# A second home for every other hidden block of the FFN in the row ends of a Macaron layer

## What was changed

In the row ends, odd hidden blocks get tiles of their own: `hf_row` for the GELU, laid over attention's `decay` and `qt`, and `h_hi_row` and `h_lo_row`, laid over the normed rows `xnw`. GELU of block c and the split of block c then wait for block c - 2 and O(c - 2). DVE's order changes with it: the split of block 1 stands behind A1's addition in place of behind O0, the splits of blocks 2 and 3 at O0 and O1 in place of O1 and O2 (each ahead of that step's `z_split`), and `xt_split` of block 2 ahead of A1's addition, that of block 3 ahead of the split of block 2. The orders of PE and ACT stay.

```diff
+HID = 2
...
+        with ExitStack() as region:
+            h_hi_row = sb("h_hi_row", [P, TOPK, S], F32R, into=region)
+            h_lo_row = sb("h_lo_row", [P, TOPK, S], F32R, into=region)
         xnw = sb("xnw", [P, NT * D])
...
+        with ExitStack() as region:
+            hf_row = sb("hf_row", [P, TOPK, S], into=region)
         decay = sb("decay", [P, S])
         qt = sb("qt", [P, S])
...
+        hid_row = (hf_row, h_hi_row, h_lo_row)
...
-        def hid_bufs(f):
-            return 2 if is_late(f) or is_first(f) else 1
-
         def hid_set(f, c):
-            return hid1 if hid_bufs(f) == 2 and c % 2 else hid0
+            if c % 2 == 0:
+                return hid0
+            return hid1 if is_first(f) or is_late(f) else hid_row
...
-                        act.wait_ge(s_hl, H_JOBS * f + TOPK * (c - hid_bufs(f)) + k + 1)
+                        act.wait_ge(s_hl, H_JOBS * f + TOPK * (c - HID) + k + 1)
...
-                elif c >= hid_bufs(f):
-                    act.wait_ge(s_ob, job_ffn(f, f"O{c - hid_bufs(f)}") + 1)
+                elif c >= HID:
+                    act.wait_ge(s_ob, job_ffn(f, f"O{c - HID}") + 1)
...
                     if name[0] == "O":
-                        if n < KC - 1:
-                            split_hidden(b + 1, n + 1, job)
                         if n == 0:
                             xt_split(b + 1, 3)
+                        if n + HID < KC:
+                            split_hidden(b + 1, n + HID, job)
                         z_split(b + 1, n, bank)
...
                     elif n < NT - 1:
-                        out_add(n, job, bank, x1, x1p)
-                        if n == 0:
-                            split_hidden(b + 1, 0, None)
                         if n == 1:
                             xt_split(b + 1, 2)
+                        out_add(n, job, bank, x1, x1p)
+                        if n < HID:
+                            split_hidden(b + 1, n, None)
```

## What the kernel has to compute

```python
x = x + 0.5 * ffn(layernorm(x)); x = x + attn(layernorm(x)); x = x + 0.5 * ffn(layernorm(x))

# ffn: per row, two of eight experts, each applied to the 16 heads of 32 features
h = gelu(einsum('bhsd,bkfd->bkhsf', xh, w1[top_idx]) + b1[top_idx])
o = einsum('bkhsf,bkdf->bkhsd', h, w2[top_idx]) + b2[top_idx]
o = (o * gate).sum(axis=1)
return (x + o) @ w3.T + b3

# attn
q, k, v, a, g = split(x @ w_in.T, 5)      # q RMS-normed, k = tanh, a = clipped sigmoid
mem = scan over chunks of 64 (cumprod of a, cumsum of k * v / prefix)
return (sigmoid(g) * (q * mem) + (1 - sigmoid(g)) * v) @ w_out.T
```

## Where the time went without the edit

| | |
|---|---|
| time, median of 3 runs | 561.6 us (561.58 to 561.8) |
| span of the profiled execution | 559.4 us |
| PE busy | 501.6 us (90%) |
| DVE busy | 398.1 us (71%) |
| ACT busy | 236.4 us (42%) |
| POOL busy | 135.6 us (24%) |
| first row end from A0 into W0, 135.0 to 158.3 us: PE, DVE, ACT busy | 22.19, 18.47, 14.95 us of 23.30 |
| the same stretch of the second row end, 234 to 257 us | 21.93, 17.35, 13.54 us of 23.00 |

### Profiler output for the unedited kernel

The page is one execution under the profiler, slowest core; times in us unless marked ns, Lnnn a source line. Parts: engine busy times, 40 slices in busy tenths (PEclk is TensorE's granted clock), DMA queues, the critical chain, the costliest instruction groups (busy, mean ns, idle before and its releaser), DMA issues.

```text
span 559.4 us, 9029 instructions
## 1 busy us (share of the span) xinstructions
PE 501.6 (90%) x3372; PEld 358.1 (64%) x3372; DVE 398.1 (71%) x752; ACT 236.4 (42%) x399; POOL 135.6 (24%) x141
## 2 busy tenths in 40 slices
PE   0547999999999999999999999999999838999997
PEld 0534776567686666768666676866667725677776
DVE  4879877986864785786478578648885756888742
ACT  0236654424715332471533347142343437666540
POOL 5140114254012224401222440133332220021220
PEclk9796999999999999999999999999999978999999
DMA  8996004000002000010200000035545042013112
GB/s 338 409 372 256 1 18 153 2 0 1 37 20 94 2 0 2 0 39 20 94 0 0 0 0 37 19 131 196 190 180 200 29 152 76 21 60 110 57 39 94
DMA packets 15939, 48.21 MB, mean 86 GB/s; under 512 B 1184, under 2 KB 1184, under 8 KB 14368
## 3 DMA queue, kind: packets, MB, share of 16 engines
q1 hardware_dynamic: 15904, 47.73, 22.8%
HBM read 39.34 MB, written 8.39 MB: 85 GB/s over the span
## 4 chain that ended last, share of the span: by engine, by line
PE 75%; DVE 7%; issue 6%; SPq 3%; POOL 3%; DMA 3%; ACT 3%; DVEq 0%; POOLq 0%; ACTq 0%
PE bank L738 11%; PE bank L739 11%; PE bank L743 11%; PE bank L414 10%; PE bank L416 9%; PE bank L415 9%; DMA route_w<-in_switch_w 3%; SPq L440 2%; POOL rs L1148 2%; PE bank L573 2%; PE bank L591 2%; PE bank L542 2%; PE bank L649 1%; PE bank L685 1%; PE bank L674 1%
## 5 line engine op out<-in xcount | busy, mean ns | idle before, releaser
L738 PE MATMUL bank<-xh,win_hi 128*128 128x512 f32 x300 | 133.7, 446 | 0.0
L739 PE MATMUL bank<-xl,win_hi 128*128 128x512 f32 x300 | 118.0, 393 | 0.0
L743 PE MATMUL bank<-xbf,win_lo 128*128 128x512 bf16 x312 | 85.2, 382 | 0.0
L1148 POOL TENSOR_TENSOR rs<-ms,neg_half 128x16 f32<-128x16 f32 x16 | 49.9, 3117 | 144.1 <-ACT ms L957 144.1
L738 PEld LDWEIGHTS bank<-xh,win_hi 128*128 128x128 f32 x300 | 56.4, 188 | 21.0 <-issue 3.2
L739 PEld LDWEIGHTS bank<-xl,win_hi 128*128 128x128 f32 x300 | 56.5, 188 | 11.1
L1135 POOL TENSOR_TENSOR xa<-xa,tables 128x512 f32<-128x512 f32 x28 | 36.8, 1331 | 67.7 <-DVE x L1375 50.2
L414 PE MATMUL bank<-w_hi,z_hi 128*128 128x512 f32 x128 | 51.8, 405 | 0.3 <-DVE z_lo L1368 0.3
L416 PE MATMUL bank<-w_hi,z_lo 128*128 128x512 f32 x128 | 50.1, 391 | 0.0
L415 PE MATMUL bank<-w_lo,z_hi 128*128 128x512 f32 x128 | 50.1, 391 | 0.0
L743 PEld LDWEIGHTS bank<-xbf,win_lo 128*128 128x128 bf16 x312 | 25.5, 98 | 35.5 <-issue 21.2
(11 more groups left out here) (198 smaller groups left out, 1017.2 us busy)
## 6 DMA issues: line engine op xcount, KB each, us to landing
raw<-in_w_in SPq DMA_DIRECT2D x4, 1280.0 KB, 11.1
route_w<-in_switch_w SPq DMA_DIRECT2D x4, 1280.0 KB, 5.3
route_w<-in_switch_w SPq DMA_DIRECT2D x9, 512.0 KB, 14.7
xa<-in_x SPq DMA_DIRECT2D x4, 1024.0 KB, 5.6
route_w<-in_switch_w SPq DMA_DIRECT2D x2, 2048.0 KB, 15.6
out<-x SPq DMA_DIRECT2D x16, 256.0 KB, 2.0
x_dram<-x1p SPq DMA_DIRECT2D x12, 256.0 KB, 2.1
xa<-x_dram SPq DMA_DIRECT2D x3, 1024.0 KB, 5.7
```

The source lines that it names most:

```text
L738: pe.matmul(bank[:], win_hi[:, c, r, k, :], xh[:, k, :], start=(k == 0), stop=False)
L739: pe.matmul(bank[:], win_hi[:, c, r, k, :], xl[:, k, :], start=False, stop=False)
L743: mm = pe.matmul(bank[:], win_lo[:, c, r, k, :], xbf[:, k, :], start=False, stop=(k == KC - 1))
L1148: pool.tensor_tensor(rs[:], ms[:], neg_half[:], ALU.pow).then_inc(s_rs, 1)
```

## A guess before measuring

PE was taken to set the row ends' time, stopping only for low parts supplied by a full DVE. Three row ends at 0.6 us each give 1.8 us, so 559.9 us was expected, between 558.6 and 561.2.

## On the chip

Change in run time: -0.32%.

The changed kernel takes 560.18 us (median of 9 runs, 560.05 to 560.66), the kernel before 561.71 us beside it (561.21 to 562.97). The ratio is 0.9968 with a 95% interval of 0.9957 to 0.9978: faster by 0.32%, that is by 1.8 us (1.2 to 2.4). The ratio is taken over all the runs; the two medians alone are 1.53 us apart.

The account below looks back on a forecast made before the run.

Parts of the forecast that it names:

- the second home is worth only what DVE's order gains: Row ends, ahead of O1 and O2: DVE works without a gap, so removed waits gain only what its new order gains.
- the home by itself is worth nothing, since DVE has no gap: Row ends, between the waits ahead of O1 and O2: DVE is full, so removing waits without reordering gains nothing.
- `z_lo` of block 0 is the piece that counts: Ahead of O2: moving its 0.70 us behind the split starts O2 0.6 us earlier, limited by hidden 3's 0.23 us on PE.
- The sum, 3 x 0.6 = 1.8 us: All three row ends: each gains 0.6 us at O2, together 1.8 us.
- PE loses about 1 us in each row end to the low parts of the hidden blocks: Row ends: PE, otherwise busy nearly throughout, stops 3.0 us in 8 waits over the whole kernel, about 1 us each.
- O1 starts where it did, less 0.1 us at most: Ahead of O1: only two pieces swap order, so O1 stays at 147.76 us, less 0.1 us at most.
- the gain would be kept behind O2: Behind O2: A2 covers block 3's split and W0 to W3 run at PE's pace, so the 0.6 us stays.
- the rival that later `z_lo` and A2's addition would hold up W0 or W1: At W0 or W1: waits for DVE's delayed pieces cancel O2's gain, giving 561.6 us; no separate chance stated.

## Looking back

### Why the prediction was right

The kernel became faster by 0.32%, to 560.18 us, and 559.9 us was forecast. The main cause: in the three row ends DVE is PE's supplier, its pieces follow one another from A0's addition to O2, and block 2's low part, for which O2 waits, comes sooner because `z_lo` of block 0 (the low part of the experts' output, needed only by the product with w3) went behind it and the second home lets it start before O1 has ended. Measured from the first matmul of hidden 0 to the first of A2, the row ends went from 11.21, 11.09 and 11.08 us to 10.54, 10.55 and 10.55 us, 1.74 us together. The mechanism was right; that the sum came out so near is in part luck, since one term was too large and another was left out.

- **That the second home is worth only what DVE's order gains** was right for three quarters of the gain. With the second home and DVE's old order, the row ends lost 0.45 us of the 1.74 and the kernel took 561.67 us against 562.18 for the kernel before; with the new order and one home they lost 0.01 us (561.89 us against 562.18). These two times do not differ from the kernel before beyond their noise; the steps in the traces do. Each half meets the other's limit: without the order the copy of block 2 stands behind `z_lo`, without the home DVE sits idle for 0.54 us (in the second row end) until O1 has been multiplied.
- **That the home by itself is worth nothing, since DVE has no gap,** is the part that failed: it gave 0.45 us. The copy of block 1 had waited for the end of O0, and without that it begins 0.16, 0.08 and 0.10 us earlier behind the piece ahead of it. In the rows of the kernel before no idle time shows this; it shows only in the distance from one start to the next.
- **That `z_lo` of block 0 is the piece that counts** was right, but its price was not. It was put at 0.70 us on DVE, cut to 0.6 us for each row end by PE's hidden 3. With this one move undone and all else as changed, the row ends took 10.98 us each instead of 10.54 and 10.55: the move gives 0.44, 0.43 and 0.43 us, 1.30 of the 1.74. PE limits it, as was said, but hidden 3's last pair took 0.33 us before O2 could start (150.76 to 151.09 us), where 0.23 was reckoned. With `z_lo` put back ahead, the copy of block 2 began 0.65 us behind it, at 247.72 against 247.07 us, and PE waited again. The Trainium skill's page "Perfetto Trace Analysis" (section "Tensor Engine Instruction (MATMUL, LD_WEIGHTS)") calls ACT and DVE strict FIFOs. These rows agree: the copy did not pass `z_lo`.
- **The sum, 3 x 0.6 = 1.8 us**, came out at 0.67 + 0.54 + 0.53 us, as 1.30 us of `z_lo`'s move and 0.44 us that the home adds. It was read off one row end and taken three times. The other two stopped elsewhere: PE waited 0.35 us ahead of hidden 2, for the low part of that block's input, and not ahead of O1. The change removes that wait (hidden 2 starts 0.4 us earlier there), but O1 starts only 0.1 us earlier, since the low part of block 1 then ends the wait. That this move bought nothing by itself shows in the kernel with the order alone: hidden 2 equally early, A2 at 11.07 us in the second row end.
- **That PE loses about 1 us in each row end to the low parts of the hidden blocks**, 3.0 us in 8 waits, was misread: the longest of them, 0.60 us, is in the first FFN (at 56.34 us), which leaves 2.4 us for the three row ends. The sum did not use this figure.
- **That O1 starts where it did, less 0.1 us at most**, was near: 0.18, 0.10 and 0.11 us.
- **That the gain would be kept behind O2** was right: A2 to W0 takes 4.13 to 4.15 us before and after, so the rival that later `z_lo` and A2's addition would hold up W0 or W1 did not come about.
- **The spans of the two profiled executions**, 559.4 and 558.4 us, show less than the cause is worth, because the stretch ahead of the first row end, in which nothing was changed, took 1.02 us longer in the second. From the first hidden 0 to the end the changed kernel is 2.02 us shorter (418.37 to 416.35), of which 1.74 lie in the row ends. Of the other 0.28 us, 0.25 lie behind the A2 of the third row end, where both kernels have the same instructions. In the 8 us that begin 116 us behind that A2, with PE busy throughout, the granted clock rises from its lower level (0.50, 1.2 GHz) to the full one (2.4 GHz), and its mean was 0.78 in the changed kernel and 0.72 before. That the change has a part in this is not shown.

### What to carry to other kernels

A second buffer lets the engine that fills it start earlier only if its queue brings that piece up earlier: look whether the engine is idle in front of the instruction that waited, and if it is not, reorder its queue together with the buffer, since either alone may gain little (here 0.45 and 0.01 us, against 1.74 together). In a full queue price each piece by whether PE needs it next; work for a later consumer (`z_lo`, an addition to the residual) goes behind the piece that PE is about to ask for. Measure such a gain from a mark inside the same stretch, and in every repetition of it, since repetitions can stop at different places.

### What the runs showed that was not expected

PE's idle time in the rows understates what a wait costs. In the whole span the waits for low parts fell from 3.0 + 0.7 us to 1.6 + 0.7, by 1.4 us, while the starts moved by 1.74 us. When nothing waits, O2 starts 0.33 us after the start of the pair of matmuls ahead of it (150.76 to 151.09 us in the changed kernel), but that pair's row lasts 0.40 us and the idle time is counted from its end: 0.07 us are lost at each such wait. In the first row end of the kernel before, hidden 2 moreover started 0.19 us later than in the changed one, and its row names no wait. The starts are the safer measure. The Trainium skill's page "Perfetto Trace Analysis" (section "Tensor Engine Instruction (MATMUL, LD_WEIGHTS)") says that the end of a TensorE instruction is a model and not a measurement. Whether the 0.07 us come of the model or of matmuls that overlap, no run here shows.

The start of the first hidden 0 lay between 141.03 and 142.32 us in the six profiled executions, though the program up to there is the same in all: a scatter of 1.3 us, as large as the effects that were looked for. Of the 1.02 us between the kernel before and the changed one, 0.45 us stand ahead of the first hidden block of the first FFN (it starts at 43.17 and 43.62 us), and nearly all the rest inside that FFN, where the granted clock from 50 to 54 us was 0.93 and 0.71.

The end scatters too. From the A2 of the third row end to the end the six took 212.50 to 213.16 us, the longer the lower the mean granted clock in the 8 us named above: 212.50 and 212.56 us at 0.81 and 0.78, 212.81 us at 0.72, and 213.13 to 213.16 us at 0.68 and 0.69 in the three kernels that had the home alone, the order alone or `z_lo` put back. With the second home alone this took back 0.35 of the 0.45 us that its row ends had gained, in the one execution that was profiled.

With A1's addition moved behind the split of block 1 too, hidden 3 waited 0.56 us for ACT's GELU (in the second row end) where it had waited for nothing that the profile named: once DVE is eased, the next wait is the chain from hidden 2 over its GELU to hidden 3. ACT itself was idle for 0.20 us ahead of that GELU, until hidden 2 had ended.
